# First three expert steps given to one expert, chosen after 28 of 32 batches, and run between the last batch's products

## The edit

After slot 28 the counts of batches 0 to 27 are complete. In slot 29 VectorE takes the expert with the most entries so far and writes the rows of the first three steps (1, 4 and 2 units, all of that expert) and its weight row. GpSimd then fetches the three table parts, the token rows of the first two steps (those of the third in slot 31), and the weights, once for all three steps; the load of expert 0's weights by the sync queue goes. Slot 32 is replaced by a list in which the small step and the first big step stand between the last batch's products on every engine. The plan leaves the seven units out and is cut into six parts, which VectorE runs between the big step's chunks. The fourth step is the first that is fetched by the plan. Tiles of the attention are placed in another order, so that those of the early steps lie over tiles that are no longer used.

The diff, cut to its core (`small` and `big` are steps 0 and 1, `end` is batch 31):

```diff
+EARLY = B - 4
+SHARED = sum(SIZES[0:3])
+assert EARLY * S * TOPK >= NE * SHARED * P
...
+        def splits_before(s):
+
+            if s.i is None and s.first < 3:
+                return Count(PIECES if s.first else 0)
+            return (s - 2) * PIECES
+
+        def weights(s, j):
+
+            return 0 if s.i is None and s.first < 3 else j % 2
+
+        def splits(s):
+
+            return s.i is not None or s.first == 0 or 3 <= s.first < STEPS
 
...
             loops = STEPS // LOOP
-            for s in range(LOOP):
+            for s in range(2, LOOP):
                 step(Count(s), s)
...
-            for s in range(B - 3, B + 1):
+            for s in range(B - 3, B):
                 slot(Count(s), s % 2)
...
+                early = s.i is None and s.first < 4
+                met = ahead(pool, Count(1) if first(s) else s - 1)
...
+            def fetch_shared():
+
+                pool.wait_ge(star_ready, 2)
+                pool.wait_ge(entries_out, EARLY * C * TOPK * 16)
+                pool.wait_ge(y_out, EARLY * 16)
+                pool.wait_ge(xe_zero, 2)
+                for n in range(3):
+                    pick_group(Count(n), n)
+                    fetch_table(Count(n), n)
+                    if n < 2:
+                        fetch_tokens(Count(n), n)
+                pick_weight(Count(0), 0)
+                fetch_weights(Count(0), 0)
+
...
+                if s.i is None and s.first == EARLY + 1:
+                    fetch_shared()
+                if has(s, -1):
+                    enter(s - 1, 1 - p)
+                if s.i is None and s.first == B - 1:
+                    fetch_tokens(Count(2), 2)
...
             def last():
+                enter(Count(B - 1), (B - 1) % 2)
                 pool.wait_ge(entries_out, B * C * TOPK * 16)
-                pool.dma_start(tab[0][:, 0, :], slots[0:P, :]).then_inc(tab_in, 16)
                 pool.wait_ge(y_out, B * 16)
-                pool.wait_ge(xe_zero, 2)
                 pool.wait_ge(out_is_x, B * 16)
-                fetch_tokens(Count(0), 0)
                 pool.wait_ge(rows_planned, 2)
-                pick_weight(Count(1), 1)
-                fetch_weights(Count(1), 1)
-                pick_group(Count(1), 1)
-                fetch_table(Count(1), 1)
-                fetch_tokens(Count(1), 1)
+                pick_group(Count(3), 3)
+                fetch_table(Count(3), 3)
+                pick_weight(Count(3), 3)
+                fetch_weights(Count(3), 3)
+                add(Count(0), 0)
+                fetch_tokens(Count(3), 3)
                 pool.wait_ge(rows_planned, 4)
 
                 def step(s, j):
...
+                end, p = Count(B - 1), (B - 1) % 2
+                small, big = (Count(0), 0), (Count(1), 1)
+                take_high(*small)
+                split_high(*small, 2)
+                ev_o(end, p, 1)
+                take_high(*big)
+                split_high(*small, 3)
+                gate(*small, 0)
+                gate(*small, 1)
+                ev_oT(end, p)
+                hidden_high(*small, 0)
+                gate(*big, 0)
+                ev_y(end, p)
+                ex_gap(end, p)
+                hidden_high(*small, 1)
+                gate(*big, 1)
+                hidden_high(*big, 0)
+                for f in range(2, FC):
+                    gate(*big, f)
+                    hidden_high(*big, f - 1)
+                    if f == take_at(1):
+                        take_high(Count(2), 2)
 
                 def step(s, j):
...
+            def share_expert():
+
+                dve.wait_ge(base_step, EARLY * 3 + 1)
+                dve.wait_ge(begin_step, 6)
+                dve.max(top_of[:, :], base[:, 0, :]).then_inc(star_step, 1)
+                dve.wait_ge(star_step, 1)
+                dve.max_index(top_at[:, :], top_of[:, :], base[:, 0, :]).then_inc(star_step, 1)
+                dve.wait_ge(star_step, 2)
+                dve.tensor_copy(star_f[:, :], top_at[:, 0:1]).then_inc(star_step, 1)
+                dve.wait_ge(star_step, 3)
+                dve.tensor_tensor(star[:, :], expert_no[:, :], star_f[:, 0:1].to_broadcast([P, NE]), ALU.is_equal)\
+                    .then_inc(star_step, 1)
+                dve.tensor_scalar(expert_at[:, 0, 2:3], star_f[:, :], float(P), None, ALU.mult).then_inc(star_step, 1)
+                for n, width, ahead_by in ((0, 1, 0), (1, 4, SIZES[0]), (2, 2, SIZES[0] + SIZES[1])):
+                    dve.tensor_scalar(star_rows[:, n:n + 1], star_f[:, :], float(UNITS * P // width),
+                                      float(ahead_by * P // width), ALU.mult, ALU.add).then_inc(star_step, 1)
+                dve.wait_ge(star_step, 8)
+                dve.tensor_scalar(weight_row[:, 0:1], expert_at[:, 0, 2:3], lane[:, 0:1], None, ALU.add)\
+                    .then_inc(star_ready, 1)
+                dve.tensor_scalar(group_row[:, 0:3], star_rows[:, :], lane[:, 0:1], None, ALU.add).then_inc(star_ready, 1)
+                dve.scalar_tensor_tensor(out=begin_at[:, 0, 0:NE], in0=star[:, :], scalar=float(SHARED),
+                                         in1=begin_at[:, 0, 0:NE], op0=ALU.mult, op1=ALU.add).then_inc(star_step, 1)
+
             def slot(s, p):
+                if s.i is None and s.first == EARLY + 1:
...
+            def plan_units():
+
...
-                tally(dve.tensor_scalar(units_of[:, 0:1], units_of[:, 0:1], -1.0, 0.0, ALU.add, ALU.max))
+                tally(dve.scalar_tensor_tensor(out=units_of[:, :], in0=star[:, :], scalar=-float(SHARED),
+                                               in1=units_of[:, :], op0=ALU.mult, op1=ALU.add))
...
+            def plan_bigs():
+
+                deal(0, 1, BIGS - 1, 4)
...
+                end, p = Count(B - 1), (B - 1) % 2
+                small, big = (Count(0), 0), (Count(1), 1)
+                take_low(*small)
+                split_low(*small, 2)
+                take_low(*big)
+                split_low(*small, 3)
+                hidden(*small, 0)
+                normalise(end, p, 0)
+                normalise(end, p, 1)
+                hidden(*small, 1)
+                hidden_low(*small, 0)
+                ev_w(end, p)
+                hidden(*big, 0)
+                choose(end, p)
+                choose_top(end, p)
+                choose_index(end, p)
+                choose_number(end, p)
+                choose_onehot(end, p)
+                choose_sum(end, p)
+                weigh(end, p)
+                weigh_first(end, p)
+                weigh_second(end, p)
+                hidden_low(*small, 1)
+                route(end, p)
+                hidden(*big, 1)
+                hidden_low(*big, 0)
+                route_place(end, p)
+                route_slot(end, p)
+                weigh_out(*small)
+                plan_units()
+                hidden(*big, 2)
+                hidden_low(*big, 1)
+                plan_bigs()
+                hidden(*big, 3)
+                hidden_low(*big, 2)
+                plan_rest()
+                hidden(*big, 4)
+                hidden_low(*big, 3)
+                plan_mids()
+                hidden(*big, 5)
+                hidden_low(*big, 4)
+                take_low(Count(2), 2)
+                plan_smalls()
+                hidden(*big, 6)
+                hidden_low(*big, 5)
+                plan_rows()
+                hidden(*big, 7)
+                hidden_low(*big, 6)
...
+                end, p = Count(B - 1), (B - 1) % 2
+                small, big = (Count(0), 0), (Count(1), 1)
+                begin("o2a", end)
+                begin("o2b", end)
+                turn(*small)
+                values(end, p, 3)
+                turn(*big)
+                up(*small, 0)
+                pe.wait_ge(xeT_lo_ready, 2)
+                d_o2(end, p, 0)
+                d_o2(end, p, 1)
+                up(*small, 1)
+                d_oT(end, p)
+                turn_hidden(*small, 0)
+                d_w(end, p, 0)
+                d_w(end, p, 1)
+                up(*big, 0)
+                pe.wait_ge(h_lo_ready, 1)
+                d_y(end, p)
+                down(*small, 0)
+                up(*big, 1)
                 for b in (0, 1):
-                    pe.wait_ge(drained[b], BANK_TOTAL[b])
-                turn(Count(0), 0)
+                    pe.wait_ge(drained[b], (uses("rt", end) - 1).value if b == BANK["rt"] else BANK_TOTAL[b])
+                turn_hidden(*small, 1)
+                down(*small, 1)
+                r_counts(end, p)
+                for f in range(2, FC):
+                    up(*big, f)
+                    if f == take_at(1) - 1:
+                        pe.wait_ge(drained[BANK["rt"]], BANK_TOTAL[BANK["rt"]])
+                        turn(Count(2), 2)
```

More of the change, by code:

```diff
@@ L181, in adaln_moe @@
         weight_row = sb("weight_row", [P, STEPS], U32)
+        top_of = sb("top_of", [P, 8])
+        top_at = sb("top_at", [P, 8], U32)
+        star_f = sb("star_f", [P, 1])
```

(163 more changed lines are left out.)

138 lines of the change are left out of this document (41 added, 97 removed).

## The computation

```python
def _L0_cond_ref(x, q_weight, k_weight, v_weight, w_weight, u_weight, styles, num_heads):
    ...
    attn = jax.nn.softmax(attn, axis=-1)
    out = jnp.einsum('bhqk,bhkd->bhqd', attn, v).transpose(0, 2, 1, 3).reshape(B, S, H)
    out = jnp.einsum('bsh,oh->bso', out, w_weight) * w_dc[:, None, :]
    skip = jnp.einsum('bsh,oh->bso', skip, u_weight) * u_dc[:, None, :]
    return out + skip

def _L0_ffn_ref(x, Wr, W1, W3, W2):
    ...
    logits = jnp.clip(xf @ Wr, -CLAMP, CLAMP)
    top_v, top_i = jax.lax.top_k(logits, K)
    ...
    oh = experts[:, None] == jnp.arange(E)[None, :]
    pos = jnp.sum(jnp.cumsum(oh.astype(jnp.int32), axis=0) * oh, axis=-1) - 1
    kept = pos < cap
    ...
    h = jax.nn.silu(jnp.einsum('ecd,edf->ecf', xe, W1)) * jnp.einsum('ecd,edf->ecf', xe, W3)
    ye = jnp.einsum('ecf,efd->ecd', h, W2)
    ...

x = x + _L0_ffn_ref(_L0_cond_ref(x, ..., cond_2048, 16), L0_ffn_Wr, L0_ffn_W1, L0_ffn_W3, L0_ffn_W2)
```

## Where the time went without the edit

| what | before |
|---|---|
| runs, median (lowest to highest) | 2087.0 us (2085.39 to 2090.87) |
| the profiled execution's own time | 2090.49 us |
| span of the profile | 2088.7 us |
| mean granted TensorE clock | 0.977 |
| TensorE busy | 1979.5 us (95%) |
| VectorE busy | 1425.2 us (68%) |
| ScalarE busy | 1122.7 us (54%) |
| GpSimd busy | 878.2 us (42%) |

### Its profile

One profiled execution on the slowest core, in us unless ns is written; L12 is line 12 of the kernel. 1 busy time (PEld: TensorE's weight loads), 2 busy tenths in 40 slices (PEclk: granted clock), 3 DMA queues, 4 the chain that ended last, 5 costly groups with the idle time before them and its releaser, 6 DMA issues.

```text
span 2088.7 us, 42860 instructions
## 1 busy us (share of the span) xinstructions
PE 1979.5 (95%) x14078; PEld 1634.4 (78%) x14078; DVE 1425.2 (68%) x3233; ACT 1122.7 (54%) x2011; POOL 878.2 (42%) x797
## 2 busy tenths in 40 slices
PE   5799999999999998489999999999999999999997
PEld 4576767777777776379898898988989889898896
DVE  6787888888888887456565665656666566665662
ACT  2465666666666666245454554545545455554552
POOL 3233333434433342244454444544445444464532
PEclk8899999999999999699999999999999999999998
DMA  3466555666665564124343141341415314134131
GB/s 108 130 136 129 141 132 128 138 131 137 143 138 136 129 138 120 65 98 147 87 157 87 27 149 28 102 149 30 149 26 163 88 27 147 24 100 144 26 87 20
DMA packets 144738, 221.46 MB, mean 106 GB/s; under 512 B 28471, under 2 KB 124348, under 8 KB 141408
## 3 DMA queue, kind: packets, MB, share of 16 engines
q1 hardware_dynamic: 106768, 110.23, 22.6%
q0 software_dynamic: 37840, 109.54, 18.9%
HBM read 223.69 MB, written 59.94 MB: 136 GB/s over the span
## 4 chain that ended last, share of the span: by engine, by line
PE 87%; DVE 4%; DMA 3%; issue 2%; SPq 2%; ACT 1%; POOL 0%; DVEq 0%; POOLq 0%; ACTq 0%
PE bank L1687 14%; PE bank L1688 13%; PE bank L1689 13%; PE bank L2010 6%; PE bank L2009 6%; PE bank L2008 6%; PE bank L1693 6%; PE bank L1745 5%; PE bank L1757 5%; PE bank L1728 5%; DMA kst<-parts_rows 2%; PE bank L1682 2%; PE bank L1793 1%; PE bank L1950 1%; SPq L526 1%
## 5 line engine op out<-in xcount | busy, mean ns | idle before, releaser
L1474 DVE TENSOR_TENSOR hid<-sg,bank 128x512 f32<-128x512 f32 (+1 forms) x306 | 191.0, 624 | 418.1 <-PE bank L1689 377.9
L941 ACT ACTIVATE sg<-bank 128x512 f32<-128x512 f32 (+1 forms) x306 | 167.7, 548 | 493.1 <-PE bank L1689 491.6
L1687 PE MATMUL bank<-xeT_hi,w_lo 128*128 128x512 f32 (+1 forms) x1152 | 422.0, 366 | 4.3 <-DVE w_lo L1455 4.3
L1688 PE MATMUL bank<-xeT_lo,w_hi 128*128 128x512 f32 (+1 forms) x1152 | 421.5, 366 | 0.0
L1689 PE MATMUL bank<-xeT_hi,w_hi 128*128 128x512 f32 (+1 forms) x1152 | 420.7, 365 | 0.0
L866 ACT ACTIVATE probs<-bank 128x512 f32<-128x512 f32 x512 | 293.0, 602 | 182.3 <-PE bank L1745 157.6
L1179 DVE TENSOR_REDUCE mx<-bank 128x2 f32<-128x512 f32 x512 | 340.6, 685 | 25.7 <-PE bank L1728 12.7
L779 POOL DMA_INDIRECT out_x<-ye,tab x135 | 236.1, 1749 | 249.4 <-DVE ye L1493 216.8
L1455 DVE TENSOR_TENSOR w_lo<-w_raw,w_hi 128x1536 fp32r<-128x1536 f32 x180 | 315.1, 1752 | 13.2 <-ACT w_hi L923 13.0
L2008 PE MATMUL bank<-w_hi,hid_lo 128*128 128x256 f32 x1080 | 308.7, 286 | 0.4 <-DVE hid_lo L1482 0.3
L2010 PE MATMUL bank<-w_hi,hid_hi 128*128 128x256 f32 x1080 | 305.2, 283 | 0.0
(11 more groups left out here) (214 smaller groups left out, 3388.4 us busy)
## 6 DMA issues: line engine op xcount, KB each, us to landing
kst<-parts_rows SPq DMA_DIRECT2D x384, 64.0 KB, 2.4
parts_rows<-qparts SPq DMA_DIRECT2D x32, 384.0 KB, 3.1
parts_rows<-kparts SPq DMA_DIRECT2D x32, 384.0 KB, 2.6
qst<-parts_rows SPq DMA_DIRECT2D x64, 192.0 KB, 2.8
x_tok<-in_x SPq DMA_DIRECT2D x32, 256.0 KB, 5.2
out_x<-x_tok SPq DMA_DIRECT2D x32, 256.0 KB, 2.5
qst<-parts_rows SPq DMA_DIRECT2D x64, 128.0 KB, 2.9
y_rows<-y_tok SPq DMA_DIRECT2D x32, 256.0 KB, 2.1
```

Source lines behind the costliest of these rows:

```text
L1687: pe.matmul(dst, st_lo, mv_hi, start=start, stop=False)
L1688: pe.matmul(dst, st_hi, mv_lo, start=False, stop=False)
```

## Timing with the edit

Run time went down by 1.7%.

| what | before | after |
|---|---|---|
| runs, median (lowest to highest) | 2088.93 us (2085.39 to 2096.54) | 2054.76 us (2053.0 to 2058.64) |
| ratio, 95% interval | | 0.983 (0.9815 to 0.9845) |
| span of the profile | 2088.7 us | 2051.3 us |
| TensorE busy | 1979.5 us (95%) | 1973.7 us (96%) |
| mean granted TensorE clock | 0.977 | 0.986 |

What follows compares the result with a forecast made beforehand. The prediction took the hand-over to be bound by latency, not TensorE: 39 idle us plus 10 us of slow clock, 49 - 7 - 5 = 37 us gained, giving 2050 us, between 2040 and 2064.

Steps and rivals of the forecast that it cites:

- 39 idle us of 85: Hand-over from attention to the experts, 825 to 910 us: TensorE busy 46 of 85 us, the 39 idle us winnable.
- 10 us for the slow clock: Hand-over: busy time at full clock is worth 4 us less at 850 to 865, about 6 at 880 to 910.
- the 4 us that the prediction counted from 850 to 865 us: TensorE's busy time there at the granted clock: 7.9 x 0.5 = 4 us less at full clock.
- a few us for the plan's work: VectorE, the plan's 13 us now between the hidden products: a few us lost.
- 2 to 3 us for the choice of the expert in slot 29: VectorE in slot 29, choosing the expert for the early steps: 2 to 3 us lost.
- such a delay only as a way to end slower: Shared fetch and expert work delay last batches over a slot, fourth step awaits weights, clock fallen: 2097 us; slower 0.03.
- The new wait: Fourth step's table and weights after the route: need about 30 us, should be covered by some 39 us of products.
- 39 us of products: After the route: seven eighths of the big step and half of the next, at about 8.7 us per 128-row unit.
- 49 us at most: Hand-over: 39 idle us plus 4 and about 6 us of slow clock, all that can be won.
- 7 of idle time kept: 825 to 850 us: most of 7.6 idle us stay, as small step's splits and turns share engines with the last batch.
- 5 for VectorE: Deduction of 5 us: a few us for the plan between hidden products, 2 to 3 us for the slot 29 choice.
- 37 us: Whole kernel's predicted gain: 49 - 7 - 5 = 37 us; chance of being faster 0.94.

## Looking back

### Why the prediction was right, and which of its terms were not

**The main cause.** The change is faster, by 34.2 us (2088.93 to 2054.76 us), because TensorE no longer stands still at the hand-over from attention to the experts. From the copy of batch 30's output to the transposes of the third step's rows the kernel took 84.9 us before and takes 45.3 us after; TensorE's idle time in this stretch fell from 35.8 to 5.3 us, and the time of the same 254 matrix instructions from 49.0 to 39.9 us, as they now run at the full clock. Three parts make up those 39.6 us (39.8 when priced one by one), and runs with parts undone gave each its price:

- Rows and weights of the first three steps are there before the plan, and the big step runs while the fourth step's are fetched: 19 us. With the last batch's work and the expert steps kept apart and the plan in one piece, so that only this was left, the stretch took 65.9 us. The price is what remains, as no run undid the early fetch itself; what went from the trace are waits for rows (19.6 us) and for split weights (4.3 us). The three steps also share one fetch and one splitting of weights (172 pieces split in the whole run for 180), which no run separates from the rows.
- The plan is cut into six parts between the big step's chunks: 13.2 us. In one piece it made TensorE wait 10.5 us for VectorE.
- The small and the first big step lie between the last batch's products: 7.6 us. With the last batch's work first the stretch took 52.9 us.

The last two undone together cost 20.6 us on the stretch and 21.2 us in the run, so they add.

**The bound.** The prediction took the hand-over to be bound by latency, 39 idle us of 85, and the stage behind it to be full. That held: after the change TensorE is busy for 30.00 us of the 30 from 880 to 910 us, and the expert stage is as full as before (1118.6 of 1120 us).

**The clock.** The prediction added 10 us for the slow clock to the 39 idle us, as the most that could be won. In the stretch the change did win 9.1 us of it, as the mean granted clock rose from 0.72 to 1.00. It came with the waits that went, and not from the clock alone: with products of a constant tile in the waits of the kernel before, the granted clock rose from 0.50 to 0.93 (865 to 880 us), but the time fell only by 2.9 us, ratio 0.9988 (0.9976 to 1.0001), which is not clear of noise. The faster products of the first step only waited longer: the second step's rows were turned 17.9 us behind the first step's, for 17.7 us without the constant products. The constant products lay behind the last batch's products, so the 4 us that the prediction counted from 850 to 865 us were not priced by them. The Trainium skill says in "TensorE: Matmul & The Clock Gate", section "What's actually happening", that "the ramp penalty is <1% of a typical kernel span"; the 9.1 us of this stretch, 0.44% of a span of 2088.7 us, agree.

**The plan on VectorE.** The prediction charged a few us for the plan's work between the big step's chunks of products. It cost nothing there: TensorE has no wait from 880 to 910 us. What it left out is the reverse, that the cutting itself carries 13.2 us.

**The slots before the hand-over.** The prediction charged 2 to 3 us for the choice of the expert in slot 29. The step from batch 27's output copy to batch 28's, in which the choice is made, grew by 1.0 us (24.4 to 25.4 us). The larger loss came from the shared fetch: the two steps behind grew from 43.9 us to 48.2 us (46.6 us in another run of the same kernel). The weights, fetched by GpSimd at 812 us, hold up the table entries that GpSimd issues behind them, which land 10.6 us after their issue; VectorE waits 3.9 us for that, and the first products behind run at a lower granted clock (0.50 from 830 to 835 us, before the change 0.79). The prediction named such a delay only as a way to end slower, and did not count it in the sum. Fetching the weights ahead of the tables instead moved the loss: VectorE no longer waited for the entries, and the step in which it had waited took 21.8 us, as before the change, but the stack loads of the last batch took 9.9 us for 2.4 us, and the two steps together 53.2 us. The Trainium skill says in "DMA: Bandwidth & Descriptors", section "Issuing engines are not separate DMA queues", that transfers started by ScalarE, SyncE or GpSimd run on the same 16 DMA engines and interleave; these 9.9 us, of loads from the sync queue beside a fetch from GpSimd, agree.

**The new wait.** The prediction held the fourth step's table and weights to be covered by 39 us of products. They are: its rows are turned at 908.3 us, and TensorE does not wait for them.

**The sum.** 49 us at most, less 7 of idle time kept, less 5 for VectorE, came to 37 us; 34.2 us were measured, and 38.0 us when both kernels ran again. That the total came out so close is partly luck, as a deduction stood under the wrong names: 5 us were not lost to VectorE's plan and choice, but 1.0 us to the choice and 2.7 to 4.3 us to the transfer of the shared weights. Of the idle time kept, 6.2 us lie from 825 to 850 us, where the prediction had them, and 4.1 us from 850 to 880 us, which it put at nothing. Between the two profiled executions the span fell by 37.4 us: 39.6 us in the stretch and 1.8 us behind it, less the 4.0 us by which the stretch began later. What the 1.8 us are is not shown.

### What to carry to other kernels

Where one stage's end decides what the next begins with, take the first work of the next by a choice that is already safe (here 28 of 32 batches suffice), fetch it early, and give the long serial plan to the gaps between its products in pieces no longer than the slack of the engine that waits. Count the slow clock as a gain only together with the wait behind which it falls: here products that do nothing in the wait brought 2.9 us, not clear of noise, while taking the waits away brought 9.1 us of shorter products. A large fetch that is moved ahead into a busy stage is paid by the small transfers issued behind or beside it: look for them by name in the chain of waits.

### What the runs showed of the hardware that was not expected

- Table entries that land within 3.2 us of their issue at the end of the kernel before took 10.6 us behind a fetch of 3.1 MB (128 partitions x 4 x 1536 x 4 bytes) from the same engine.
- 24.4 us is the usual step of the attention, but single steps of 26 to 31 us occur early in most runs, where the kernels do the same, at other places in each run. One profiled execution was 13 us late, nearly all of it from such steps (batch 27 at 780.9 for 767.8 us), so runs of these kernels are compared best by a stretch that the change touches.
- A product of a constant 128x128 f32 tile with itself takes about 0.24 us (130 of them from 866.0 to 897.5 us), and eight transposes of the same size 1.04 us together, 0.13 us each.
